# Two difference tiles of an edge-operator stage moved from PSUM to SBUF

### What is the reference?

```python
def get_operator(x):
    p3 = ((1, 1), (1, 1))
    p2 = ((1, 0), (1, 0))
    b1 = _norm(0.5 * _corr(x, SOBEL_X, p3) + 0.5 * _corr(x, SOBEL_Y, p3))
    b2 = _norm(0.5 * _corr(x, SCHARR_X, p3) + 0.5 * _corr(x, SCHARR_Y, p3))
    b3 = _norm(_corr(x, LAPLACE3, p3))
    b4 = _norm(0.5 * _corr(x, ROBERTS_X, p2) + 0.5 * _corr(x, ROBERTS_Y, p2))
    b5 = _norm(0.5 * _corr(x, PREWITT_X, p3) + 0.5 * _corr(x, PREWITT_Y, p3))
    return jnp.concatenate([b1, b2, b3, b4, b5], axis=1)

y = get_operator(x)
y = conv3x3(y, conv1_w, conv1_b)
y = maxpool2(y)
...
```

### What does the change do?

`td` and `tf`, the two diagonal differences that VectorE makes in each chunk, were each in a bank of PSUM. They become SBUF tiles of the same shape and type. VectorE still writes them in two subtractions and reads them in three operations (maps 0, 1 and 4). Order, semaphores and all other tiles stay as they are; two PSUM banks are left unused.

```diff
+        td = m.sb("td", [P, CR, W])
+        tf = m.sb("tf", [P, CR, W])
...
-        td_bank = m.bank("td")
-        tf_bank = m.bank("tf")
-        td = td_bank[:, :].rearrange("p (y x) -> p y x", x=W)
-        tf = tf_bank[:, :].rearrange("p (y x) -> p y x", x=W)
...
-                v.tensor_tensor(td, px(1, 1), px(-1, -1), ALU.subtract)
-                v.tensor_tensor(tf, px(-1, 1), px(1, -1), ALU.subtract)
+                v.tensor_tensor(td[:], px(1, 1), px(-1, -1), ALU.subtract)
+                v.tensor_tensor(tf[:], px(-1, 1), px(1, -1), ALU.subtract)
...
-                v.scalar_tensor_tensor(out=to(0), in0=td, scalar=1.0, in1=te[:, u], op0=ALU.mult, op1=ALU.add, accum_out=acc[:, 0, c:c + 1])
-                v.scalar_tensor_tensor(out=to(1), in0=td, scalar=0.6, in1=te[:, u], op0=ALU.mult, op1=ALU.add, accum_out=acc[:, 1, c:c + 1])
+                v.scalar_tensor_tensor(out=to(0), in0=td[:], scalar=1.0, in1=te[:, u], op0=ALU.mult, op1=ALU.add, accum_out=acc[:, 0, c:c + 1])
+                v.scalar_tensor_tensor(out=to(1), in0=td[:], scalar=0.6, in1=te[:, u], op0=ALU.mult, op1=ALU.add, accum_out=acc[:, 1, c:c + 1])
...
-                v.scalar_tensor_tensor(out=to(4), in0=tf, scalar=2.0, in1=tg[:, u], op0=ALU.mult, op1=ALU.add,
+                v.scalar_tensor_tensor(out=to(4), in0=tf[:], scalar=2.0, in1=tg[:, u], op0=ALU.mult, op1=ALU.add,
```

### What did one profiled run look like?

The page is one execution under the profiler, slowest core; times in us unless marked ns, Lnnn a source line. Parts: engine busy times, 40 slices in busy tenths (PEclk is TensorE's granted clock), DMA queues, the critical chain, the costliest instruction groups (busy, mean ns, idle before and its releaser), DMA issues. The chain is left out here.

```text
span 21574.0 us, 374304 instructions
## 1 busy us (share of the span) xinstructions
PE 16893.6 (78%) x128728; PEld 6938.1 (32%) x128728; DVE 14748.9 (68%) x15487; ACT 13325.5 (62%) x23402; POOL 10455.8 (48%) x6534
## 2 busy tenths in 40 slices
PE   6888888888833688888888849999998234667999
PEld 2333333333300122222222215555554012223444
DVE  8999999999921588888888836656666217773111
ACT  6999999989822566666666628877887223342111
POOL 5777877777700477777777730000001217772000
PEclk9999999999966899999999968888998667888999
DMA  2000000000098200000000041211112896662111
GB/s 72 12 12 12 12 11 12 11 12 12 12 174 153 54 18 18 18 19 18 18 18 18 17 90 24 36 34 33 33 37 65 181 208 133 115 116 58 44 43 41
DMA packets 1599601, 1091.42 MB, mean 51 GB/s; under 512 B 761144, under 2 KB 1452577, under 8 KB 1574057
## 3 DMA queue, kind: packets, MB, share of 16 engines
q1 hardware_dynamic: 1497624, 945.76, 21.1%
q0 software_dynamic: 26624, 100.67, 1.7%
q10 hardware_dynamic: 74448, 33.14, 0.6%
HBM read 863.66 MB, written 215.64 MB: 50 GB/s over the span
## 5 line engine op out<-in xcount | busy, mean ns | idle before, releaser
L323 DVE TENSOR_TENSOR l_mx<-l_p_v,l_puN 128x2048 f32<-128x2048 f32 x2560 | 5635.4, 2277 | 143.6 <-PE l_p_s L538 131.4
L538 PE MATMUL l_p_s<-l_mx,l_w2z 128*32 128x512 f32 x32768 | 3821.9, 610 | 578.5 <-ACT l_mx L450 307.3
L343 POOL TENSOR_TENSOR l_mx<-l_pv,l_puP 128x2048 f32<-128x2048 f32 x1024 | 3715.7, 3645 | 318.1 <-PE l_p_s L538 312.7
L1210 DVE TENSOR_TENSOR_SCAN l1m_hs<-l1m_da,l1m_carry,l1m_pu 128x512 f32<-128x512 f32 x2304 | 2823.6, 1267 | 106.3 <-ACT l1m_da L1126 2.2
L1868 ACT ACTIVATE l1d_ab<-l1d_pt 128x1024 f32<-128x1024 f32 x2304 | 2301.9, 1025 | 710.5 <-PE l1d_pt L1622 692.0
L1259 POOL TENSOR_TENSOR l1m_hc<-l1m_hs,l1m_cs 128x1024 f32<-128x1024 f32 x1152 | 2710.1, 2353 | 9.2 <-DVE l1m_hs L1210 5.8
L469 ACT ACTIVATE l_mx<-l_pv,l_puP 128x128 f32<-128x128 f32 x8192 | 2446.9, 393 | 0.8
L1746 DVE TENSOR_SCALAR l1d_hat<-l1d_ab 128x1024 f32<-128x1024 f32 x2304 | 1622.2, 704 | 824.1 <-ACT l1d_ab L1868 523.1
L1200 DVE TENSOR_TENSOR l1m_pu<-l1m_pu,l1m_bs 128x512 f32<-128x512 f32 x2304 | 1476.5, 687 | 755.2 <-PE l1m_pu L955 755.2
L450 ACT ACTIVATE l_mx<-l_mx 128x2048 f32<-128x2048 f32 x1024 | 1954.6, 1909 | 51.4 <-POOL l_mx L343 51.2
L1126 ACT ACTIVATE l1m_da<-l1m_pr,l1m_an 128x512 f32<-128x512 f32 x2304 | 1459.0, 684 | 823.4 <-PE l1m_pr L948 775.6
(11 more groups left out here) (326 smaller groups left out, 24257.5 us busy)
## 6 DMA issues: line engine op xcount, KB each, us to landing
n_xt<-x_after SPq DMA_DIRECT2D x48, 2048.0 KB
l3a_xs<-x_after SPq DMA_DIRECT2D x384, 256.0 KB, 5.2
l1o_img<-x_after SPq DMA_DIRECT2D x32, 2032.0 KB, 17.5
l_img<-x_after SPq DMA_DIRECT2D x32, 2032.0 KB, 17.6
l3a_xe<-x_after SPq DMA_DIRECT2D x480, 96.0 KB, 2.1
l1m_sq<-seq SPq DMA_DIRECT2D x256, 144.0 KB
n_xt<-in_x_dram SPq DMA_DIRECT2D x16, 2048.0 KB
l_xs<-in_x_dram SPq DMA_DIRECT2D x128, 256.0 KB, 2.9
```

The costliest lines, as they stand in the source:

```text
L323: v.tensor_tensor(mx[:, r % QB, :, :, :], columns.unsqueeze(1).broadcast_to([P, 4, G, P]), rows.broadcast_to([P, 4, G, P]), ALU.max).then_ ...
L343: g.tensor_tensor(mx[:, r % QB, :, :, :], pv[:, u, :, :].unsqueeze(1).broadcast_to([P, 4, G, P]), rows.broadcast_to([P, 4, G, P]), ALU.add ...
L538: ins = pe.matmul(p_s[R * q:R * (q + 1), 512 * u:512 * (u + 1)], w2z[:, 31 - r:63 - r], mx[:, r % QB, q, :, :].rearrange("p t v -> p (t v) ...
L1210: dve.tensor_tensor_scan(hs[:, p % 3, part, :], da[:, p % 3, part, :], pu[:, LC * bank:LC * (bank + 1)], carry[:, u, c:c + 1], ALU.mult, A ...
```

### How long did it take before?

| | |
|---|---|
| time, median of 3 runs | 21575.52 us (21570.66 to 21626.4) |
| the profiled execution's own time | 21575.52 us |
| its span in the profile | 21574.0 us |
| stage l3a's first to last VectorE chunk | 17875.8 to about 19557 us of the span |
| in 17978 to 19540 us (1562 us): PE, DVE, ACT, POOL busy | 1080.83, 1236.56, 628.07, 1232.71 us |
| granted TensorE clock there | 0.84 of full speed |

### Did it help?

Change in run time: +0.56%.

| | before | after |
|---|---|---|
| median of 20 runs | 21576.24 us | 21689.24 us |
| lowest to highest | 21502.76 to 21645.43 us | 21614.7 to 21835.94 us |
| span of the profiled execution | 21574.0 us | 21726.9 us |
| first to last addition on t1 and t2 (128 chunks) | 1671.3 us | 1791.0 us |
| GpSimd's seven operations of a chunk, busy in all | 1368.3 us | 1422.2 us |

The ratio is 1.0056, 95% interval 1.0041 to 1.007: slower by 113 us at the medians. Between the first and the last chunk of the stage the trace is 119.7 us longer. A further 32.7 us of the profiled execution lie ahead of the first chunk (17881.13 us before, 17913.83 after), in code that is the same. The runs of the kernel before differ by 143 us from lowest to highest, those of the kernel after by 221 us, so nothing is read into that part.

A forecast was written before the change was run, and what follows sets the result against it. The prediction took a chain of GpSimd and VectorE chunk work to bound the stage. Losing 1.5 us in each of 82 cycles gives 123 us; it forecast 21700 us, range 21640 to 21780.

The forecast's parts named there:

- the chain of chunks, totals and weights: GpSimd and VectorE chunk work bounds the stage; weights, last convolution steps and next refill follow the totals; TensorE waits 359 us.
- take turns by whole operations: In the chunks, GpSimd and VectorE alternate wherever VectorE reads two SBUF sources; five turns a chunk become eight.
- a turn: In a chunk, GpSimd's te addition took 1.27 us beside idle VectorE, 1.73 beside working: about 0.45 us each.
- 1.5 us a chunk and a cycle of 11.9 us: Loss taken for each chunk where both engines run; over 82 cycles, 123 us.
- its two sums: Per-chunk loss reckoned two ways: 1.35 us for GpSimd, up to 2.0 us by VectorE's own queue.
- the 1.35 us of the three turns: Three more turns a chunk at 0.45 us each, charged to GpSimd.
- up to 3.2 us a chunk in VectorE's own queue: Three VectorE operations each slower by up to 1.08 us; against some 1.2 us of waiting, up to 2.0 us.
- chunks 0 and 1 lose nothing: These chunks are run with GpSimd idle, so no loss was counted for them.
- The strongest way to no change: Operations fall into GpSimd's gaps or VectorE's waits: below 0.5 us a chunk, 40 us or less; within 0.3% 0.12.

### Why was the prediction right?

The main cause: from chunk 2 to chunk 7 of every image, and through all of the first, GpSimd and VectorE work at the same time, and a VectorE operation with both sources in SBUF and a GpSimd operation do not run together: whichever starts second is held up. The move to SBUF made eight such VectorE operations out of five in each chunk. Each costs the chunk's cycle 0.44 to 0.51 us: with five the cycle measured 10.44 us, with six (tf moved alone) 10.88, with seven (td moved alone) 11.39, with eight 11.89. With tf moved to SBUF and t3 (the sum of t1 and t2, read by map 2) to PSUM there are five again, and the cycle is 10.43 us and the time 0.9995 of before. With GpSimd silent a chunk's additions are 5.05 us apart and a map from td takes 0.68 us, whichever memory td is in.

Point by point:

- The prediction said that the chain of chunks, totals and weights sets the end of each image, so that what a chunk loses is paid in full. Right: 75 cycles longer by 1.45 us are 109 us, seven in the first image (distances of 11.7 and 12.0 us against 10.4) add 10, and the stretch from first to last chunk is 119.7 us longer. Measured over 20 runs: 21576.24 to 21689.24 us, 113 us.
- It took the two engines to take turns by whole operations wherever VectorE reads two SBUF sources. Right; td, read twice, cost 0.95 us a cycle when moved alone and tf, read once, 0.44, so it is the reads that count. Each of the two moves also added one write to SBUF, and no cost is left over for it. One thing must be added to the rule: two SBUF sources do not make the VectorE operation itself slow if it starts first. The addition on t1 and t2 has both sources in SBUF and took 692 ns in the median of the kernel before; there the GpSimd operation beside it is the one that is held (lines in the last section).
- It priced a turn at 0.45 us, from a GpSimd addition of 1.27 us that took 1.73 beside VectorE. Right: by the count of turns the cycle grew by 0.44, 0.51 and 0.50 us. It took 1.5 us a chunk and a cycle of 11.9 us, and 1.45 and 11.89 were measured. That it came so close is in part luck: its two sums gave 1.35 us by GpSimd and up to 2.0 us by VectorE's queue, and 1.5 was a choice between them.
- It put the 1.35 us of the three turns on GpSimd's own operations. Here the step was wrong in its place, though its size came out. GpSimd has seven operations a chunk. Five of them were held before; after, all seven are in every other chunk, so little more can be added to them: their busy time grew by 53.9 us (1368.3 to 1422.2), 0.66 us in each of 82 chunks. The other half is idle time ahead of a chunk, from 375.6 to 441.7 us, 66.1 us: VectorE finishes its maps later, ScalarE normalises later, and GpSimd waits 1.98 us for it in every other chunk. The two halves make 120.0 us. The sum comes out without the split: GpSimd's seven operations at their quickest, 8.2 us a chunk, plus 0.45 us for each of eight turns is 11.8 us, whichever engine does the waiting.
- It feared up to 3.2 us a chunk in VectorE's own queue, less 1.2 of waiting. VectorE's eight operations grew by 182 us, 2.2 us a chunk, and its wait ahead of the addition on t1 and t2 fell by 59.1 us (216.7 to 157.6), 0.7 us a chunk. Both were smaller than named, and the holds moved from one operation to another: the map from tp fell from 1385 to 1103 ns in the mean while the second map from td rose from 681 to 1364.
- It held that chunks 0 and 1 lose nothing. Right: chunk 0 to chunk 2 took 20.45 us before and 20.60 after in the mean.
- The strongest way to no change was that the added holds would fall where an engine waited anyway. The waits that the two engines have are no such room. In the kernel before, VectorE waited some 1.16 us for GpSimd ahead of its addition; with tf moved alone one of its operations grew by 0.9 us, less than that wait, and the cycle still grew by 0.44 us. And when, in the kernel after, ScalarE normalised a chunk ahead of squaring another, GpSimd's idle time ahead of a chunk fell from 0.87 to 0.45 us in the mean and the cycle only from 11.89 to 11.79 us, because further VectorE operations were then held. A cycle without that wait was not measured.

The Trainium skill, SBUF — State Buffer, section "Who interferes with whom", states that a VectorE instruction with two SBUF inputs contends with a GpSimd instruction that reads SBUF, and that one with at most one SBUF input does not (outside the 2-port modes). Its section "Summary: rules for kernel authors" says that the second of the two to issue blocks fully until the first finishes. This case's traces agree: the maps with one source in PSUM were never above 692 ns, those with two SBUF sources took up to 1.78 us beside a working GpSimd. Map 2 changed from the second kind to the first by nothing but t3's move (1502 to 677 ns in the median). And where the VectorE operation started first, it took 0.69 us and GpSimd's was held.

What was not tried: the same two kernels with GpSimd's work left out. That its absence removes the cost is read from the chunks that VectorE makes while GpSimd waits. Fewer than five such operations a chunk were not measured either.

### What carries over to other kernels?

Where VectorE and GpSimd work side by side, count VectorE's operations with two SBUF sources: a temporary in a spare PSUM bank takes each of its reads out of the count, and here each was worth 0.44 to 0.51 us of a 10.44 us cycle. Estimate the cycle as GpSimd's unheld operations plus one share for each such VectorE operation (measured here for five to eight beside seven GpSimd operations, not beyond), and do not count on the idle time that either engine shows: VectorE's 1.16 us a chunk did not save tf's read from costing 0.44 us. The gain is there only in stretches where both engines run; in the trace an operation whose maximum is far above its minimum tells such a stretch. Its median can mislead: that of the map from tp fell from 1756 to 682 ns while the stage grew slower.

### What did the runs show of the hardware?

A hold does not cost both sides alike. A 512-element VectorE operation goes from 0.68 to as much as 1.79 us, about one whole GpSimd operation more (those take 1.03 to 1.27 us at their quickest). A GpSimd operation of 1.27 us goes to 1.73 us. So VectorE's busy time overstates the cost: 182 us more busy for 119.7 us of stage, and the one operation added by tf alone grew by 0.9 us in the median (680 to 1568 ns) while the cycle grew by 0.44. The 0.45 us is measured; no run takes it apart further.

Who starts first decides who is held. In the kernel before (start, duration, [idle before]):

```profile
18792.40 1.72 POOL L2214 TENSOR_TENSOR l3a_tg<-l3a_th,l3a_tv 128x512 f32<-128x512 f32 x1
18794.27 1.71 POOL L2205 TENSOR_TENSOR l3a_tv<-l3a_xn 128x512 f32<-128x512 f32 x1
...
18794.15 0.69 DVE L2250 TENSOR_TENSOR l3a_t<-l3a_t 128x512 f32<-128x512 f32 x1 [1.16 <-POOL l3a_tg L2214]
18794.76 1.76 DVE L2253 SCALAR_TENSOR_TENSOR l3a_maps<-l3a_tp 128x512 f32<-128x512 f32 x1
```

VectorE's addition starts as GpSimd's tg ends, 0.12 us ahead of GpSimd's next operation, and takes 0.69 us with both sources in SBUF; that next operation takes 1.71 us where its quickest is 1.27. The map from tp comes behind it and takes 1.76 us.

With three operations added, the cycle no longer repeats each chunk but every second one, 11.8 and 12.1 us in turn (11.7 and 12.0 in the first image). A single chunk's distance misleads there by 0.3 us. The 11.89 us above is a mean of five distances, three short and two long; the first four of them give 11.93.
